# Softmax attentions staggered by one more tile, two expert layers and simple attention entered by halves, activation tables loaded ahead

**Profiler page.** The page is one execution under the profiler, slowest core; times in us unless marked ns, Lnnn a source line. Parts: engine busy times, 40 slices in busy tenths (PEclk is TensorE's granted clock), DMA queues, the critical chain, the costliest instruction groups (busy, mean ns, idle before and its releaser), DMA issues. The chain is left out here.

```text
span 700.7 us, 12782 instructions
## 1 busy us (share of the span) xinstructions
PE 592.6 (85%) x5205; PEld 470.0 (67%) x5205; DVE 485.2 (69%) x821; ACT 231.0 (33%) x417; POOL 318.2 (45%) x286
## 2 busy tenths in 40 slices
PE   4696868779955987999999999999897588688996
PEld 1255735567853565988888888888894334556885
DVE  3887279766556768678778888878662766576664
ACT  0265426543323433213040403030204057253550
POOL 6332225000024288869696978778406257100000
PEclk9899989969987999899999999999999799799999
DMA  9900060000000109949595967777712000008301
GB/s 281 316 2 2 1 236 2 1 1 1 1 0 0 31 31 213 238 101 257 110 250 109 230 165 175 175 176 176 175 70 112 0 1 2 1 4 330 121 31 30
DMA packets 25993, 72.89 MB, mean 104 GB/s; under 512 B 5632, under 2 KB 11504, under 8 KB 25328
## 3 DMA queue, kind: packets, MB, share of 16 engines
q1 hardware_dynamic: 23248, 65.24, 35.5%
q10 hardware_dynamic: 2688, 6.84, 2.9%
HBM read 66.76 MB, written 1.11 MB: 97 GB/s over the span
## 5 line engine op out<-in xcount | busy, mean ns | idle before, releaser
L1671 PEld LDWEIGHTS psum<-stage,big 128*128 128x128 f32 x1280 | 152.8, 193 | 8.5 <-DVE big L1504 2.2
L1671 PE MATMUL psum<-stage,big 128*128 128x128 f32 x1280 | 155.4, 276 | 3.3 <-DVE big L1504 1.8
L618 POOL TENSOR_TENSOR rstd<-vareps,minus_half 128x4 f32<-128x4 f32 x22 | 22.3, 1014 | 176.1 <-DVE vareps L995 176.1
L692 POOL TENSOR_TENSOR big<-big 128x512 f32<-128x512 f32 x43 | 55.1, 1282 | 10.3 <-DVE big L1351 10.3
L1351 DVE TENSOR_TENSOR big<-psum,big 128x1024 f32<-128x1024 f32 x43 | 52.4, 1220 | 6.4 <-PE psum L1538 5.7
L1536 PE MATMUL psum<-KX_r,ctxR_sb_r 128*128 128x512 f32 x128 | 54.9, 429 | 0.0
L1538 PE MATMUL psum<-KX_r,PT_r 128*128 128x512 f32 x128 | 50.6, 395 | 0.0
L1537 PE MATMUL psum<-stage_r,PT_r 128*128 128x512 f32 x128 | 50.5, 394 | 0.0
L855 ACT ACTIVATE KX_r<-stage 128x1280 fp32r<-128x1280 f32 x8 | 10.2, 1273 | 105.0 <-DMA stage<-in_w_l 105.0
L906 ACT ACTIVATE PB<-PB,rsum 128x64 f32<-128x64 f32 x128 | 31.5, 334 | 40.4 <-DVE rsum L1343 40.4
L1536 PE MATMUL psum<-PT_r,stage_r 128*128 128x512 f32 x100 | 43.8, 438 | 0.0
(11 more groups left out here) (275 smaller groups left out, 1376.0 us busy)
## 6 DMA issues: line engine op xcount, KB each, us to landing
stage<-in_w_l SPq DMA_DIRECT2D x16, 512.0 KB, 7.0
gate_ring<-kept_outputs SPq DMA_DIRECT2D x32, 256.0 KB, 8.5
VX<-kept_outputs SPq DMA_DIRECT2D x32, 256.0 KB, 4.9
stage<-in_w_l ACTq DMA_DIRECT2D x1, 4224.0 KB, 28.6
OC<-kept_outputs SPq DMA_DIRECT2D x16, 256.0 KB, 9.9
XT<-kept_outputs SPq DMA_DIRECT2D x16, 256.0 KB, 8.2
small<-kept_outputs SPq DMA_DIRECT2D x16, 256.0 KB, 7.6
PB<-kept_outputs SPq DMA_DIRECT2D x16, 256.0 KB, 6.1
```

The source lines that it names most:

```text
L692: settle(pool.tensor_tensor(yb[:, :, 0:4, :], yb[:, :, 0:4, :], yb[:, :, 4:8, :], ALU.add))
L1671: ins = pe.matmul(ACC[:, 128 * t:128 * t + 128], x[:, 128 * t:128 * t + 128], w, start=first and t % 4 == 0, stop=True, skip_group_check=True)
```

**Timings so far.**

| | before |
|---|---|
| time, median of 3 runs | 702.7 us (702.32 to 703.13) |
| the profiled execution | 702.55 us, its span 700.7 us |
| TensorE busy | 592.6 us (85%) |
| VectorE busy | 485.2 us (69%) |
| ScalarE busy | 231.0 us (33%) |
| GpSimd busy | 318.2 us (45%) |
| granted TensorE clock, mean | 0.941 of full |

**Reference program.**

```python
x = x + softmax_attention_16_heads(norm(x), ctx, ctx)      # L0, causal, head width 8
x = x + experts_8(norm(x))                                 # L0: gelu(x w1) w2, by position
x = x + softmax_attention_16_heads(rope(norm(x) Wq), ...)  # L1, head width 8
x = x + routed_experts_16_top4(norm(x)) + shared(...)      # L1: silu(x w1) * (x w3), w2
x = x + softmax(norm(x) ctx^T / sqrt(128)) ctx             # L2, "simple attention", one head
x = x + expert_attention_and_relu_net(norm(x))             # L2, 16 heads x 8 experts
x = x + masked_attention_16_heads(ctx, norm(x))            # L3, head width 8
# L3 experts: each expert takes its 32 highest tokens of a batch
logits = x @ Wg + bg; probs = softmax(logits, over tokens)
vals, idx = top_k(probs, 32)
x = x + scatter(idx, vals * (relu(relu(tok w1 + b1) w2 + b2) w3 + b3))
```

**Patch.**

- In all three softmax attentions, the transpose of the probabilities of tile t - 2 (before: t - 1) follows the scores of tile t, and all later steps move back by one tile; ScalarE does the exponential last in each step.
- Second attention: the queries are projected and rotated ahead of the values.
- First experts: the second half's transpose and projection move around tile 3. Second experts and last experts: the first products are made half by half as the halves of the normalised input arrive; router scores and logits go to ACC.
- Simple attention runs scores, exponential, transpose and product by halves.
- An activation on one column of `unused` loads ScalarE's table ahead of the stage that uses it.
- Last experts: `L3_LAG` 3 to 5, two more relu buffers, three of the rounded upper parts written by ScalarE, the output bias later. Two of GpSimd's row additions and weight splits move later.

The diff, cut to its core:

```diff
+L3_LAG = 5
+HI_ON_ACT = (1, 2, 3)
 OUT_SLOT = 0
 STAGE = max(L0W, L1_AT + L1W, L3W)
...
             if t < T:
                 job(f"s{i}.{t}", 2, 1)
-            if t == 0 and i:
+            if t == (i == 1) and i:
                 queries(i, 1)
-            if i == 1 and t == 1:
+            if i == 1 and t == 2:
                 job("v1.1", 2, 4)
...
+            def load_table(function):
+
+                act.activation(unused[:, :], ident[:, 0:1], function)
...
-                    if t < T:
-                        wait_read(act, f"s{i}.{t}")
-                        act.activation(PB[:, t % 3, :], PB[:, t % 3, :], ACT.Exp, scale=8.0 ** -0.5)\
-                            .then_inc(at_exp, 1)
-                    if 1 <= t <= T:
-                        u = t - 1
+                    if 2 <= t < T + 2:
+                        u = t - 2
                         if u >= 2:
                             act.wait_ge(ot_full, 8 * ATT[i] + u - 1)
...
+                    if t == T + 2 and next_table is not None:
+                        load_table(next_table)
+                    if t >= 3:
+                        u = t - 3
                         act.wait_ge(ot_full, 8 * ATT[i] + u + 1)
                         if u >= 2:
                             act.wait_ge(acc_full, ACC_COUNT[f"att{i}"] + u - 1)
                         act.activation(OT[u % 2], OT_acc[u % 2], ACT.Copy).then_inc(ot_read, 1)
-                    if i != 0 and t == 7:
+                    if t < T:
+                        wait_read(act, f"s{i}.{t}")
+                        act.activation(PB[:, t % 3, :], PB[:, t % 3, :], ACT.Exp, scale=8.0 ** -0.5)\
...
-            columns(4)
+            columns(4, halves=(0,))
             split_qkv(0)
+            columns(4, halves=(1,))
             for p in range(2):
                 wait_read(act, "s2", p + 1)
                 act.activation(half(PB[:, 0, :], p), half(PB[:, 0, :], p), ACT.Exp, scale=128.0 ** -0.5)\
                     .then_inc(at_exp, 1)
-            split_qkv(1)
-            for p in range(2):
                 wait_full(act, "p2", p + 1)
                 act.activation(half(PT[0], p), half(slot("p2"), p), ACT.Copy).then_inc(read("p2"), 1)
-
+            split_qkv(1)
+            load_table(ACT.Sigmoid)
...
-                if m == 2 and e >= 4:
-                    act.wait_ge(l3_gated, e - 3)
-                act.activation(A1[e % 2] if m == 1 else A2[e % 4], slot(name), ACT.Relu,
+                if m == 2 and e >= 6:
+                    act.wait_ge(l3_gated, e - 5)
+                if m == 1 and e in HI_ON_ACT:
+                    if e >= 2:
+                        wait_full(act, f"h2.{e - 2}")
+                    act.activation(A1_hi[e % 2], slot(name), ACT.Relu, bias=row("b1_3")[:, e:e + 1])\
+                        .then_inc(a1_upper, 1)
+                act.activation(A1[e % 2] if m == 1 else A2[e % 6], slot(name), ACT.Relu,
                                bias=row(f"b{m}_3")[:, e:e + 1]).then_inc(read(name), 1)
...
             add_next(1)
-            values(1, row("bv1"), 1, [0])
+            second_queries(0)
             scale(3, X, 1)
             scaled(3)
-            second_queries(0)
             attention_and_norm(1, 1, 4, [(w_l1_lo[:, m], w_l1[:, m], w_l1_hi[m], FF_PARTS["w1"] + m + 1)
                                          for m in range(2)], lambda p: lower_x("x1", X_lo, XT[1], X_hi, p),
-                               {0: lambda: second_queries(1), 1: lambda: values(1, row("bv1"), 1, [1])})
-
-            wait_read(dve, "rt")
+                               {0: lambda: values(1, row("bv1"), 1, [0]), 1: lambda: second_queries(1),
+                                2: lambda: values(1, row("bv1"), 1, [1])})
+
...
                 dve.tensor_tensor(p2[:, q], s2, over(mx[:, q], P, 2), ALU.subtract).then_inc(read("s2"), 1)
-            dve.wait_ge(at_exp, 18)
-            settle(dve.tensor_reduce(rsum[:, 0:8], p2, AX.X, ALU.add))
-            settle(dve.reciprocal(rsum[:, 0:8], rsum[:, 0:8]))
-            for t in range(T):
-                wait_full(dve, "o2", t // 4 + 1)
-                ins = dve.scalar_tensor_tensor(out=X[:, t, :], in0=slot("o2")[:, 128 * t:128 * t + 128],
-                                               scalar=rsum[:, t:t + 1], in1=X[:, t, :], op0=ALU.mult, op1=ALU.add)
-                if t % 4 == 3:
-                    ins.then_inc(read("o2"), 1)
-                    wait_read(dve, "o2", t // 4 + 1)
-                    if t == 7:
-                        scale(6, X, 0)
-                    stats_of(6, X, t // 4)
+
+            def simple_sums(p):
+
+                q = slice(4 * p, 4 * p + 4)
+                dve.wait_ge(at_exp, 17 + p)
+                settle(dve.tensor_reduce(rsum[:, q], p2[:, q], AX.X, ALU.add))
+                settle(dve.reciprocal(rsum[:, q], rsum[:, q]))
+
+            def simple_out(p):
+
+                wait_full(dve, "o2", p + 1)
+                for t in range(4 * p, 4 * p + 4):
+                    ins = dve.scalar_tensor_tensor(out=X[:, t, :], in0=slot("o2")[:, 128 * t:128 * t + 128],
+                                                   scalar=rsum[:, t:t + 1], in1=X[:, t, :], op0=ALU.mult, op1=ALU.add)
+                ins.then_inc(read("o2"), 1)
+                wait_read(dve, "o2", p + 1)
+
+            simple_scores(0)
+            simple_sums(0)
+            simple_scores(1)
+            simple_out(0)
+            stats_of(6, X, 0)
+            simple_sums(1)
+            simple_out(1)
+            scale(6, X, 0)
+            stats_of(6, X, 1)
+            scaled(6, [0])
+            lower_x("x2", X2_lo, XT[1], X2_hi, 0)
             scale(6, X, 1)
-            scaled(6)
-            for p in range(2):
-                lower_x("x2", X2_lo, XT[1], X2_hi, p)
+            scaled(6, [1])
+            lower_x("x2", X2_lo, XT[1], X2_hi, 1)
 
             def rope2_products(hp, m):
...
+                if e in HI_ON_ACT:
+                    dve.wait_ge(a1_upper, HI_ON_ACT.index(e) + 1)
+                else:
+                    settle(dve.tensor_copy(A1_hi[e % 2], A1[e % 2]))
...
             dve.scalar_tensor_tensor(out=logits, in0=work, scalar=0.0, in1=logits, op0=ALU.is_lt, op1=ALU.mult)\
                 .then_inc(l3_val, 1)
-            first_parts(3)
-            wait_full(dve, "vt", 1)
-            dve.tensor_copy(small[:, 256:384], slot("vt")[:, 0:128]).then_inc(read("vt"), 1)
-            wait_read(dve, "vt")
-            settle(dve.tensor_tensor(rest, rowgate, over(row("b3_3"), T), ALU.mult))
-            settle(dve.tensor_reduce(outbias, rest, AX.X, ALU.add))
+            for e in range(3, L3_LAG + 1):
+                first_parts(e)
+
+            def output_bias():
...
-                for t in range(T + 3):
...
-                    if 1 <= t <= T:
-                        u = t - 1
+                    if 2 <= t < T + 2:
+                        u = t - 2
                         name = f"p{i}.{u}"
                         pe.wait_ge(at_exp, 8 * ATT[i] + u + 1 + 2 * (i == 3))
...
-                    if 2 <= t < T + 2:
-                        u = t - 2
+                    if 3 <= t < T + 3:
+                        u = t - 3
                         if u == 0:
...
                         pe.wait_ge(ot_read, 8 * ATT[i] + u + 1)
                         for g in range(2):
                             c = slice(128 * g, 128 * g + 128)
                             ins = pe.transpose(OR_acc[u % 2][:, c], OT[u % 2][:, c], ident)
...
             pe.wait_ge(ld_wb, 16)
-            project_values(1, weight("wv1"), [0])
             columns_there(2, 0)
             both = (("q1a", "wq1"), ("q1b", "wq1p"))
             for name, part in both:
                 s = take(pe, f"{name}.0")
                 done(pe.matmul(s[:, 0:512], weight(part), half(XT[0], 0), start=True, stop=True), f"{name}.0")
+            project_values(1, weight("wv1"), [0])
             attention(1, QT, lambda p: pe.wait_ge(q_ready, p + 1), None, (1, lambda: wait_read(pe, "v1.1", 4)),
-                      {0: lambda: half_queries(2, 1, both), 1: lambda: project_values(1, weight("wv1"), [1])})
+                      {1: lambda: half_queries(2, 1, both), 2: lambda: project_values(1, weight("wv1"), [1])})
             attention_out(1)
...
                 columns_there(3, p)
                 for t in range(4 * p, 4 * p + 4):
-                    ins = pe.matmul(s[:, 16 * t:16 * t + 16], XT[1][:, 128 * t:128 * t + 128], weight("w_gate"),
+                    ins = pe.matmul(ACC[:, 16 * t:16 * t + 16], XT[1][:, 128 * t:128 * t + 128], weight("w_gate"),
                                     start=True, stop=True)
-            done(ins, "rt")
-            pe.wait_ge(ff_lo, FF_PARTS["x2"])
+                if p == 1:
+                    ins.then_inc(router_full, 1)
+                pe.wait_ge(ff_lo, FF_PARTS["x1"] + 1 + p)
+                for m in range(2):
+                    name = f"{'GU'[m]}.0"
```

(108 more changed lines are left out.)

112 lines of the change are left out of this document (57 added, 55 removed).

**Predicted.** TensorE was taken to set the end in the long stages, the diff acting where it waits in between. Terms 4 + 2.5 + 4 + 2 + 2 + 1.5 + 5 = 21 us, taken as 17 for a nearly full VectorE: 685.5 us, range 678 to 694.

**Effect.** The kernel now needs 1.3% less time.

| | before | after |
|---|---|---|
| time, median (4 runs each) | 702.91 us | 694.14 us (693.12 to 694.61) |
| ratio, 95% interval | | 0.9873 [0.9857, 0.989] |
| span of the profiled execution | 700.7 us | 692.7 us |
| TensorE busy | 592.6 us | 600.5 us |
| granted TensorE clock, mean | 0.941 | 0.927 |

What follows compares the result with a forecast made beforehand.

Steps and rivals of the forecast that it cites:

- The stagger removes the waits at both ends of an attention: First attention: scores 7 start some 2 us sooner, filling the end waits of 1.63 and 2.70 us; about 4 us won.
- The first experts' entry wins 2 us: Entry of the first experts: an earlier second half and the table loaded ahead win 2 us.
- The second attention wins 4 us: Queries ahead of values take value additions and a normalisation out of a 4.87 us wait; about 4 us with the fuller loop.
- part returns inside the loop: Second attention: part of the wait removed by moving the queries comes back inside the loop, where VectorE is then fuller.
- Simple attention by halves: Looks like 5 us; counted as 2 us, as GpSimd's second weight subtraction (2.89 us) stands ahead of the square root.
- The router's entry and the sigmoid tables: Sigmoid tables loaded ahead (1.28 us each) and the router's entry together win 1.5 us.
- The lag of 5 gives 5 us: Last experts: two more experts' products (2.8 us each) run in TensorE's idle time before the first gated product; 5 us off.
- the chain to the first gate keeps its length: Last experts: logits come some 1.7 us later, but two casts of 0.69 us are gone, so the length stays.
- The third attention, 2.5 us: Third softmax attention: same shape as the first, so the later transposes win about 2.5 us.
- A slower end of about 709 us: Extra pipeline step costs 3.4 us per attention without removing waits, later logits delay every gate; chance of slower 0.04.

**Why the prediction was half right.**

It forecast 17 us, 685.5 us; 8.8 us came, 694.14 us, 0.1 us beyond the upper end of its range. It had the direction right. Two parts of the gain have a run of their own. With the transposes of the probabilities one tile later (the stagger) as the only change, the kernel before got 4.4 us faster (ratio 0.9937). With the lag of the last experts' third product put back from 5 to 3, the changed kernel got 3.2 us slower by the ratios (0.9918 against 0.9873), and its last experts took 92.8 us instead of 87.8 in the trace. The entries by halves, taken together, brought nothing net: they won some 1.7 us in the first experts, nothing in the second, and lost 1.9 us in simple attention and 1.2 to 1.6 us in the last experts. The largest single loss was two weight subtractions of GpSimd in simple attention: with both moved aside, that stage took 28.5 us instead of 32.9, and the kernel's ratio was 0.9812. Against the forecast the two stages furthest off are this one, 4.8 us short, and the first experts, 3.6 us short, whose first products ran at the lower TensorE clock.

- **The stagger removes the waits at both ends of an attention, about 4 us in the first.** It removed them (1.63 and 2.70 us, both 0 after), and the attention got 2.3 us shorter, 3.0 us with the stagger alone. The wait moved: TensorE now waits 2.75 us for a division that VectorE does behind the next norms. The step that failed is the one that took both ends as free.
- **The first experts' entry wins 2 us.** The stage got 1.6 us longer (28.4 to 30.0 us). With the stagger alone the stage, unchanged in code, took 31.6 us at a granted clock of 0.84 instead of 1.00: the wait that the lower clock followed had moved from inside the attention to just ahead of the experts, and their first products ran at the lower level, 1.2 GHz: sixteen took 3.68 us where the kernel before took 2.02 us. The moved second half and the table loaded ahead, together, won back 1.7 us of that. One of the seven traces with this wait has full clock again 4 to 6 us sooner and the stage at 28.85 us, so the loss is 0.4 to 1.6 us from execution to execution. The prediction priced waits, and not at which clock the work behind them runs.
- **The second attention wins 4 us, by the queries and the loop.** 2.5 us came, 1.95 us of it from the stagger alone. The scores did start 3.7 us sooner, but the next transposes waited 3.56 us for the value additions that had been put behind, so the new order brought 0.5 us. The forecast "part returns inside the loop" was right in kind; nearly all returned.
- **Simple attention by halves: 5 us by its shape, 2 us because GpSimd's second subtraction stands ahead of the square root.** That mechanism was right, but the stage got 2.8 us longer, 4.8 us from the forecast and the step furthest off. What was missed is the first subtraction: it now ran beside a VectorE normalisation, which took 3.68 us instead of 1.11. With both subtractions moved aside the same halves took 28.5 us, with them 32.9 us, and whole in the kernel before 30.2 us. Even unhindered the halves are worth 1.7 us, not 5. The Trainium skill, SBUF — State Buffer, section "SBUF: two separate sides", says that GpSimd shares a port pair with those VectorE instructions that run in a two-port mode or, where the GpSimd instruction reads SBUF, have two inputs in SBUF: an exclusive lock that the first one holds for its whole instruction while the other fully blocks. The trace agrees, both for this normalisation, which ended 0.08 us after the subtraction beside it, and for a 4-column instruction that took 2.69 us instead of 0.17 and ended 0.03 us after another; in which mode the two ran, no trace here shows.
- **The router's entry and the sigmoid tables, 1.5 us.** The second experts' stretch is 0.9 us longer (59.2 to 60.1 us), and it is so with the stagger alone too. There TensorE waits 2.37 us (0.64 us before) for the second transposes; the entry by halves filled that wait, but in the first 22 us TensorE was busy 2.7 us longer, at a clock of 0.69 instead of 0.77.
- **The lag of 5 gives 5 us, the chain to the first gate keeps its length.** With lag 3 the changed kernel's last experts took 4.9 us more: a wait of 4.0 us for the first gated tile, and slow products behind it. In the kernel before that wait was only 1.8 us, so 4.9 us is not what the lag takes off the kernel before: with lag 5 and the entry whole, the stage took 86.2 us, 3.8 us less than before, and as the change was made 87.8 us, 2.2 us less. The entry by halves put slow products ahead of the second half's transposes, so the logits came 9.30 us after the first transposes instead of 8.25, and the first gated tile 0.8 us later (at lag 3). With the entry whole again that stage got 1.2 to 1.6 us shorter, of the 2.8 us by which the changed kernel with lag 3 is longer there than the kernel before; the rest is open. The lag's mechanism was right, its size too large by the same oversight: the entry had been counted as free.
- **The third attention, 2.5 us, because it has the first one's shape.** 2.45 us in the profile of the change, but 0.7 to 0.9 us in the six other kernels with the stagger; the larger figure is not a property of the change. The waits at its ends were 1.25 and 1.32 us before, not 1.63 and 2.70.
- **A slower end of about 709 us.** Its terms were not added up; three times 3.4 us on 702.7 us would alone be 712.9 us. No kernel measured here was slower than the one before.
- **Not forecast:** the split of the net's norm, where VectorE's scaling for the next norm now stands ahead of a 1.1 us scaling of the net instead of behind it, took 1.2 us off (28.8 to 27.6 us). And 3 us of the profile's difference lie in expert attention at a higher clock, in code that the change leaves alone; all seven kernels with the stagger show 3.0 to 5.5 us less there, the 1.2 us of the net's norm included in six of them. So of the stagger's 4.4 us the attentions and the stages right behind them account for 1.0 us in the trace. The runs don't say whether the rest belongs to the change or to that one profile of before.

**What to carry to other kernels.**

Count a removed wait only after asking which instruction waits next on the same engine and at which clock the work behind the moved gap will run: here a removed wait of 2.7 us came back as a 2.75 us wait for another engine with slow products behind it, and scores that started 3.7 us sooner were followed by a new wait of 3.6 us. Work that is moved to fill idle time wins only where the queue it lands in has room: the two experts' products that the lag brings forward filled a wait of 4.0 us, while value additions and weight subtractions that were put elsewhere met a waiting engine. Before moving an SBUF subtraction of GpSimd, look at what VectorE does in the same microseconds.

**What the hardware showed unexpectedly.**

- An instruction of VectorE on 4 columns took 2.69 us, not 0.17, beside a 2.88 us subtraction of GpSimd, while reductions and differences from PSUM beside the same subtraction kept their 0.69 us, in the kernel before as in the experiments.
- A wait on TensorE that moved by a few us went with another clock in the stage behind it. With 2.70 us ahead of the attention's last transposes the first experts took 22.3 us of busy time at a granted clock of 1.00; with 2.75 us ahead of the attention's last product, ending 2 us ahead of the experts' first transposes instead of 5.5 us, the same products took 25.9 to 26.1 us at 0.83 to 0.84 in six traces, and 24.5 us at 0.90 in a seventh. How long the lower level lasted was not the same from one execution to the next: 6.8 us in that seventh trace and 10.2 to 13.7 us in the others.
